# A top-p search shared by two engines: one halving handed from ScalarE to VectorE in the second of two steps, and a shorter verdict

## The diff under test

In the second step ScalarE makes 5 of the 11 halvings in place of 6, and VectorE 6 in place of 5. ScalarE's constants become immediate values inside its instructions. The factor 16384, by which the probabilities were scaled when they were split, goes into the exponential's bias, so `e` itself is scaled; one small step that divided it out again falls away. The verdict loses one reduction: four reductions read the transposed flags directly. In the second step the ties' mask is issued ahead of the register load that reads the verdict (and made again in `narrow`), and the mix of the product is placed behind the low half of the probabilities. In the first step the low half of the mix is placed ahead of the register load. The search's range `SEARCH` changes from log(20480) + 0.05 to log(20480 / 0.95).

```diff
@@ -34,10 +34,10 @@
...
 
-SEARCH = math.log(N / (1.0 - P_TOP)) + 0.05
+SEARCH = math.log(N / (0.95 * (1.0 - P_TOP)))
 STEPS = 22
 HALVINGS = (6, 11)
-SCALAR_HALVINGS = (3, 6)
+SCALAR_HALVINGS = (3, 5)
 KB = 1024
@@ -133,7 +133,7 @@
...
 
-SHARES, SHARE_STEPS = 15, 11
+SHARES, SHARE_STEPS = 14, 10
 
@@ -862,14 +862,12 @@
...
     ratios = factors[:, 0:STEPS]
-    inv_norm = factors[:, 32:32 + NT]
+    inv_norm = [factors[:, 32 + k:33 + k] for k in range(2)]
     wide = factors[:, 48:96]
-    first_inverse, minus_one, half_nodes = (factors[:, 22 + k:23 + k] for k in range(3))
-    steps_up = [factors[:, 25 + k:26 + k] for k in range(SCALAR_HALVINGS[s])]
     scalar_steps, all_steps = SCALAR_HALVINGS[s], HALVINGS[s]
     vector_steps = all_steps - scalar_steps
-    act_links, dve_links = 5 * scalar_steps + 1, 3 * vector_steps + (21 if first_step else 37)
-    narrow_links = 4 * (STEPS + 1 - all_steps) + 7 + SHARES + 2 * first_step
+    act_links, dve_links = 5 * scalar_steps + 1, 3 * vector_steps + (19 if first_step else 34)
+    narrow_links = 4 * (STEPS + 1 - all_steps) + 7 + SHARES + (2 if first_step else 1)
     top8, sums8, cross8 = wide[:, 0:8], wide[:, 8:16], wide[:, 16:24]
@@ -994,27 +992,27 @@
...
                 dve.wait_ge(max_chain, t + 1)
-                dve.tensor_scalar(of(lane, NEG_MAX), of(lane, MOST), -1.0, None, ALU.mult).then_inc(maxed, 1)
+                dve.tensor_scalar(of(lane, NEG_MAX), of(lane, MOST), -1.0, math.log(AT_SCALE), ALU.mult, ALU.add).then_inc(maxed, 1)
 
...
                 dve.wait_ge(p_high, t)
-                dve.scalar_tensor_tensor(halves[:, 1, :], spare, AT_SCALE, halves[:, 0, :], ALU.mult, ALU.subtract).then_inc(p_low, 1)
+                dve.tensor_tensor(halves[:, 1, :], spare, halves[:, 0, :], ALU.subtract).then_inc(p_low, 1)
 
...
 
-            def finish_product(t):
+            def finish_product(t, lane):
 
...
                     dve.wait_ge(a_high, t - 1)
-                    dve.scalar_tensor_tensor(a_halves[:, 1, :], ps_a, column(inv_norm, t - 2), a_halves[:, 0, :],
+                    dve.scalar_tensor_tensor(a_halves[:, 1, :], ps_a, inv_norm[lane], a_halves[:, 0, :],
                                              ALU.mult, ALU.subtract).then_inc(a_low, 1)
...
                     dve.wait_ge(z_kept, t - 1)
-                    dve.scalar_tensor_tensor(result, ps_a, column(inv_norm, t - 2), result, ALU.mult, ALU.add).then_inc(mixed, 1)
+                    dve.scalar_tensor_tensor(result, ps_a, inv_norm[lane], result, ALU.mult, ALU.add).then_inc(mixed, 1)
 
@@ -1045,17 +1043,17 @@
...
                         row_max(t + peek, 1 - lane)
-                    if exists(t, -2):
-                        finish_product(t)
                 if here:
...
                 if first_step and exists(t, -2):
-                    finish_product(t)
+                    finish_product(t, lane)
                 if exists(t, -1):
                     low_of_probs(t)
+                if not first_step and exists(t, -2):
+                    finish_product(t, lane)
                 if here:
@@ -1065,10 +1063,11 @@
...
                     narrow_to_eight(chain, lane, e, target)
-                if first_step and exists(t, -2):
+                if here:
+                    decide(t, chain, lane, e, target)
+                elif first_step:
                     low_of_mix(t)
                 if here:
-                    decide(t, chain, lane, e, target)
                     assert chain.n == dve_links, (chain.n, dve_links)
@@ -1084,7 +1083,6 @@
...
                     chain.count(dve.reciprocal(w_inv, w))
-                    chain.count(dve.tensor_scalar(near, target, 1.0 - 2e-6, None, ALU.mult))
                     chain.link(dve.scalar_tensor_tensor(spare, e, w, e, ALU.is_ge, ALU.mult, accum_out=sl))
@@ -1098,39 +1096,40 @@
...
                     chain.count(dve.scalar_tensor_tensor(flags[:, 0:1], w, 1.5, surplus, ALU.mult, ALU.is_lt))
-                    chain.link(dve.reciprocal(norm, sl))
+                    chain.count(dve.reciprocal(inv_norm[lane], sl))
+                    chain.wait()
                     chain.link(dve.transpose(flags_t, flags))
-                    chain.link(dve.tensor_reduce(worst, flags_t, AXIS.X, ALU.max))
                     for k in range(4):
-                        chain.count(dve.tensor_scalar(quarter[0:1, k:k + 1], worst[32 * k:32 * k + 1, :], 1.0, None, ALU.mult))
+                        chain.count(dve.tensor_reduce(quarter[0:1, k:k + 1], flags_t[32 * k:32 * k + 1, :], AXIS.X, ALU.max))
                     chain.wait()
                     chain.link(dve.tensor_reduce(verdict, quarter[0:1, :], AXIS.X, ALU.max))
-                    chain.count(dve.tensor_scalar(column(inv_norm, t), norm, 1.0 / AT_SCALE, None, ALU.mult))
+                    if exists(t, -2):
+                        low_of_mix(t)
                 else:
                     chain.count(dve.tensor_tensor(found, sl, sums8[:, 7:8], ALU.max))
-                    share(t, chain, target, 0)
+                    share(lane, chain, target, 0)
                     chain.wait()
-                    chain.count(dve.tensor_tensor(flags[:, 0:1], found, near, ALU.is_lt))
-                    share(t, chain, target, 1)
+                    chain.count(dve.tensor_scalar(flags[:, 0:1], found, 1.0 + 2e-6, target, ALU.mult, ALU.is_lt))
+                    share(lane, chain, target, 1)
                     chain.wait()
                     chain.count(dve.transpose(flags_t, flags))
-                    share(t, chain, target, 2)
-                    chain.wait()
-                    chain.count(dve.tensor_reduce(worst, flags_t, AXIS.X, ALU.max))
-                    share(t, chain, target, 3)
+                    share(lane, chain, target, 2)
                     chain.wait()
                     for k in range(4):
-                        chain.count(dve.tensor_scalar(quarter[0:1, k:k + 1], worst[32 * k:32 * k + 1, :], 1.0, None, ALU.mult))
-                    share(t, chain, target, 4)
+                        chain.count(dve.tensor_reduce(quarter[0:1, k:k + 1], flags_t[32 * k:32 * k + 1, :], AXIS.X, ALU.max))
+                    share(lane, chain, target, 3)
                     chain.wait()
                     chain.count(dve.tensor_reduce(verdict, quarter[0:1, :], AXIS.X, ALU.max))
-                    for step in range(5, SHARE_STEPS):
-                        share(t, chain, target, step)
-                        if step + 1 < SHARE_STEPS:
-                            chain.wait()
+                    for step in range(4, SHARE_STEPS):
+                        share(lane, chain, target, step)
+                        chain.wait()
+                    wait(dve, p_turned, 16 * t)
+                    dve.tensor_scalar(tied, spare, w, corr, ALU.is_equal, ALU.mult).then_inc(tie_found, 1)
                 missing = dve.value_load(verdict, min_val=0, max_val=1)
...
                     chain.wait()
+                    if not first_step:
+                        dve.wait_ge(tie_found, t + 1)
                     narrow(t, lane, e, target)
@@ -1139,9 +1138,7 @@
...
                 else:
-                    wait(dve, p_turned, 16 * t)
-                    dve.tensor_scalar(tied, spare, w, corr, ALU.is_equal, ALU.mult).then_inc(refined, 1)
-                    dve.wait_ge(refined, t + 1)
+                    dve.wait_ge(tie_found, t + 1)
                     dve.tensor_tensor(spare, spare, tied, ALU.add).then_inc(added, 1)
@@ -1166,15 +1163,16 @@
...
                 for step in range(SHARE_STEPS):
-                    share(t, chain, target, step)
-                    if first_step or step + 1 < SHARE_STEPS:
-                        chain.wait()
+                    share(lane, chain, target, step)
+                    chain.wait()
                 if first_step:
...
                     chain.count(dve.tensor_tensor(spare, spare, e, ALU.add))
+                else:
+                    chain.count(dve.tensor_scalar(tied, spare, w, corr, ALU.is_equal, ALU.mult))
                 assert chain.n == narrow_links, (chain.n, narrow_links)
 
-            def share(t, chain, target, step):
+            def share(lane, chain, target, step):
 
@@ -1199,22 +1197,14 @@
...
                 elif step == 9:
-                    chain.count(dve.reciprocal(norm, norm))
+                    chain.count(dve.reciprocal(inv_norm[lane], norm))
                     chain.count(dve.tensor_tensor(corr, frac, w, ALU.mult))
-                elif step == 10:
-                    chain.count(dve.tensor_scalar(column(inv_norm, t), norm, 1.0 / AT_SCALE, None, ALU.mult))
 
...
                     dve.memset(ratios[:, k:k + 1], halving(k))
-                for k in range(scalar_steps):
-                    enough, lacking = next_cut(k, all_steps)
-                    dve.memset(steps_up[k], 0.5 / enough + 0.5 / lacking)
-                dve.memset(half_nodes, N / 2.0)
-                dve.memset(minus_one, -1.0)
```

(23 more changed lines are left out.)

## The program it belongs to

```python
def adj_from_feats(Xa, W1, W2, W3):
    Q = Xa @ W1
    K = Xa @ W3
    logits = Q @ W2 @ K.T / TAU
    order = jnp.argsort(-logits, axis=1)
    vals = jnp.take_along_axis(logits, order, axis=1)
    probs = softmax(vals, axis=1)
    csum = jnp.cumsum(probs, axis=1)
    k_i = jnp.sum(csum < 0.9, axis=1) + 1
    keep = jnp.arange(n)[None, :] < k_i[:, None]
    masked = jnp.full_like(logits, -jnp.inf).at[rows, order].set(jnp.where(keep, vals, -jnp.inf))
    return softmax(masked, axis=1)
...
for s in range(2):
    A = adj_from_feats(Xa, W1, W2, W3)
    Xf = R @ Xf
    Xa = A @ Xa
    Z = Z + (Xf @ U1s[s] + Xa @ U2s[s])
```

## Where the time went without the edit

| | before |
|---|---|
| time, median of 3 runs | 2710.84 us (2708.36 to 2712.55) |
| the profiled execution's own time | 2714.19 us |
| its span in the trace | 2712.4 us |
| mean granted TensorE clock | 0.856 of full speed |
| busy in the span: TensorE / VectorE / ScalarE | 1912.8 / 1737.7 / 1544.7 us |
| second step's tiles, 1410 to 2155 us (745 us): TensorE / VectorE / ScalarE busy | 399.34 / 625.82 / 575.36 us |
| the same in one stretch of 50 us, 1700 to 1750 us | 34.03 / 41.17 / 47.76 us |
| first step's tiles, 755 to 1330 us (575 us) | 481.22 / 399.60 / 392.41 us |

### Profiler output for the unedited kernel

How to read it: one execution, slowest core, us unless ns; L and a number is a source line. 1 busy time by engine, 2 the same in 40 slices (tenths; PEclk the granted TensorE clock), 3 DMA queues, 4 the chain that set the end, 5 groups by cost and what they waited for, 6 DMA issues and landing times. The chain is left out here.

```text
span 2712.4 us, 29561 instructions
## 1 busy us (share of the span) xinstructions
PE 1912.8 (71%) x8651; PEld 795.8 (29%) x8651; DVE 1737.7 (64%) x2800; ACT 1544.7 (57%) x2102; POOL 161.4 (6%) x159
## 2 busy tenths in 40 slices
PE   4969999977538999999526575617656020999989
PEld 2532222223413344444202232202222000444434
DVE  3138999942568777776158888888888746505411
ACT  2437777731387777774399999829994013512200
POOL 0001111102100000000000000000000021001100
PEclk9979999989869999999757887858788565999999
DMA  5320001021123333333502212111212132421111
GB/s 208 125 75 0 32 1 31 1 74 46 37 63 75 74 73 73 74 78 77 188 12 48 50 35 56 29 23 33 57 38 44 27 138 107 200 78 32 27 32 39
DMA packets 253347, 170.15 MB, mean 63 GB/s; under 512 B 205032, under 2 KB 212072, under 8 KB 249000
## 3 DMA queue, kind: packets, MB, share of 16 engines
q1 hardware_dynamic: 252944, 168.41, 22.1%
q10 hardware_dynamic: 288, 0.52, 0.1%
HBM read 87.05 MB, written 30.47 MB: 43 GB/s over the span
## 5 line engine op out<-in xcount | busy, mean ns | idle before, releaser
L169 PE MATMUL banks<-arena 128*128 128x512 f16 (+1 forms) x2496 | 574.0, 392 | 276.4 <-DMA arena<-arena 234.4
L169 PEld LDWEIGHTS banks<-arena 128*128 128x128 f16 x2496 | 245.6, 103 | 621.9 <-DMA arena<-arena 257.4
L545 DVE SCALAR_TENSOR_TENSOR arena<-arena,scratch 128x1024 f32<-128x1024 f32 x256 | 312.7, 1284 | 38.3 <-ACT arena L522 38.3
L522 ACT ACTIVATE arena<-arena,scratch 128x1024 f32<-128x1024 f32 x256 | 273.1, 1138 | 94.5 <-PE banks L594 84.2
L588 PE MATMUL banks<-arena,scratch 128*64 128x512 f32 x1024 | 240.3, 609 | 33.5 <-DVE arena L545 26.8
L1260 ACT ACTIVATE scratch<-arena,norm,stats 128x2048 int8<-128x2048 f32 x112 | 234.5, 2094 | 3.7
L1258 ACT ACTIVATE scratch<-arena,norm,stats 128x2048 int8<-128x2048 f32 x112 | 234.0, 2089 | 2.3
L1338 PE MATMUL banks<-arena 128*128 128x512 f16 x1024 | 226.7, 380 | 0.0
L1025 DVE SCALAR_TENSOR_TENSOR scratch<-arena,norm 128x2048 int8<-128x2048 f32 x96 | 225.3, 2347 | 1.2
L1330 PE MATMUL banks<-arena,qk_weight 64*128 64x512 f32 x128 | 58.2, 1056 | 204.7 <-ACT arena L1280 195.5
L1286 ACT ACTIVATE arena<-arena 128x2048 f16<-128x2048 f32 x32 | 61.0, 1907 | 150.5 <-DVE arena L1145 145.7
(11 more groups left out here) (274 smaller groups left out, 2926.1 us busy)
## 6 DMA issues: line engine op xcount, KB each, us to landing
arena<-in_adj_t SPq DMA_DIRECT2D x16, 1024.0 KB, 4.8
arena<-in_adj SPq DMA_DIRECT2D x16, 1024.0 KB, 7.4
arena<-u_rows SPq DMA_DIRECT2D x4, 2048.0 KB, 9.8
x_rows<-arena SPq DMA_DIRECT2D x8, 1024.0 KB, 4.3
y_rows<-arena SPq DMA_DIRECT2D x32, 256.0 KB, 2.3
arena<-x_rows SPq DMA_DIRECT2D x2, 4096.0 KB, 17.8
arena<-in_x SPq DMA_DIRECT2D x4, 1024.0 KB, 14.1
arena<-in_x SPq DMA_DIRECT2D x1, 4096.0 KB, 16.4
```

What stands on the lines that cost most here:

```text
L169: last = pe.matmul(out, left(a, k), right(b, k), start=first and n == 0, stop=final and n == len(terms) - 1)
L522: act.activation(weights[:, slot * 4 + q, :], u_all[r % 2][:, q, :], ACT.Exp, bias=bias).then_inc(exp_done, 1)
L545: dve.scalar_tensor_tensor(w, w, d_at(m.dst_floor, t, quad * 4 + q), m.adj_t[:, t, half * HALF:(half + 1) * HALF], ALU.max, ALU.mult).then ...
```

## Expected

The prediction took ScalarE to set the second step's pace, then VectorE after the handover. Turns 28 us, plus 3.3 for the first tile, minus 2.8 for masks made twice: 28 us less, 2683 us, range 2625 to 2708.

## Measured

Run time went down by 0.55%.

The changed kernel takes 2695.88 us (2695.56 to 2697.45, 5 runs) against 2711.14 us, the median of 5 runs of the kernel before: a ratio of 0.9945, 95% interval [0.9935, 0.9956], 15 us less. Its profiled span is 2695.5 us against 2712.4.

The account below looks back on a forecast made before the run.

Parts of the forecast that it names:

- The first step's turns should not move: First step: its turns were forecast unchanged, adding nothing to the sum.
- The pace passes from ScalarE to VectorE in the second step: Second step: ScalarE would need about 36.5 us a turn, so VectorE, at 40.6 us, becomes the pacemaker.
- the halving cost VectorE: Second step: VectorE takes over one halving, adding 2.89 us to its turn.
- the 3.10 us of waiting before the mix: Second step: VectorE's wait for ScalarE's copy goes, as the mix moves behind other work and ScalarE starts the copy earlier.
- 1.8 forecast: Second step, VectorE's turn: about 1.3 us less, mask under the verdict's wait; about 0.5 less, shorter verdict, one share step fewer.
- The turn was forecast at 40.6 us: Second step, VectorE: 42.62 + 2.89 - 3.10 - about 1.3 - about 0.5; 2.0 us less in some 14 turns, 28 us.
- the forecast's own turn of 42.62 us: Second step before the change: time between two 128x2048 VectorE passes of one place, with two waits listed, 3.10 and 1.40 us.
- That this needs the handover: Second step: one halving of about 6.2 us leaves ScalarE, which sets the pace, so it would need about 36.5 us.
- The first tile's search: Second step, first tile: nothing hides its search, so moving a halving gives 6.2 - 2.9 = 3.3 us more.
- Two tiles fall back: Second step: two tiles take the long narrowing, about 55 us each, and make the mask twice, 1.4 us each.
- its larger uncertainty: Number of fallbacks: the search's range grows by 0.0013; one tile may drop out (2627 us) or join (2740 us).

## Afterwards

### Why the prediction was right in the sum and wrong in its parts

The forecast was 2683 us, 28 us less than before, all of it in the second step; 15 us were measured. That it lay in the range is luck: by the spans the shorter work gave about 75 us in place of 28, and a third tile in the fallback, which the forecast had left out of its sum, took 58 back.

Three kernels take the 15 us apart. The search's new range alone, put into the kernel before, leaves one tile in the fallback in place of two: 2656.1 us, 56 less (the kernel before took 2711.88 in those runs). The whole change but for the factor 16384 in the first step's exponential leaves the same one tile: 2587.87 us, another 68 less, and this is the shorter work (the 7 us that the 75 have more are an idle time of VectorE that this kernel has and the changed one has not). That factor brings two tiles more into the fallback: 2695.88 us, 108 more.

**The main cause of what the shorter work gave is the constants inside ScalarE's instructions.** With them read from memory again, and everything else of the change kept, the kernel took 2731.14 us against 2695.88: 35 us, more than twice the net gain. By the traces 24.4 of these lie in the first step, 1.8 ahead of the second step's first add and 6.9 behind it; these 6.9 are for the most part an idle time of VectorE that came back (5.2 us, last section) and not ScalarE's longer passes. Each 128x2048 pass of ScalarE with scale and bias from memory took 2.09 us; with the bias as an immediate value it took 2.00, with both 1.91 (before, then two groups of after):

```profile
L1260 ACT ACTIVATE scratch<-arena,norm,stats 128x2048 int8<-128x2048 f32 x112 | 234.5, 2094 | 3.7
```

```profile
L1249 ACT ACTIVATE scratch<-arena,stats 128x2048 int8<-128x2048 f32 x96 | 192.2, 2002 | 3.1
...
L1249 ACT ACTIVATE scratch<-arena 128x2048 int8<-128x2048 f32 x32 | 61.1, 1910 | 1.0
```

The Trainium skill, on the page "ScalarE: Activation LUTs", section "What ACT_TABLE_LOAD costs", gives about 93 ns for each operand that is read from memory; the trace agrees, 92 ns for each of the two.

**"The first step's turns should not move": wrong, and the largest miss among the gains.** The first step went from 584.8 to 558.1 us. Its limit is TensorE, but TensorE waits in each turn for a small ScalarE copy that stands in ScalarE's order behind two halvings. The forecast took the first step for TensorE's and left that wait out. Shorter passes cut it from 3.0 to 2.0 us, and then the product, 14.81 us in most turns, took 13.12 in most, with a granted clock of 1.00 in place of 0.88. Of the 26.7 us 24.4 are lost again when only the constants are returned to memory (582.5 us), so VectorE's shorter verdict had little part in it. Nor had an idle time of 5.2 us on VectorE in every third turn of before (25.9 us in 5 times): it is gone from the kernel with the constants in memory as well, whose first step is slow. That the shorter wait is what keeps the clock up was not tested by itself, and before the change both lengths of the product follow waits of 3.0 us.

**The pace passes from ScalarE to VectorE in the second step: right.** ScalarE's waits for VectorE's add went from 2 to all 16 tiles. The terms: the halving cost VectorE 2.90 us (2.89 forecast); the 3.10 us of waiting before the mix went; from the start of the last wide pass ahead of the verdict to the end of the mask it took 7.55 us (1660.19 to 1667.74) where it took 9.06 (1699.04 to 1708.10), 1.5 us less against 1.8 forecast. The mask does run under the read of the verdict. The turn was forecast at 40.6 us and measured at 39.65: the forecast's own turn of 42.62 us holds a third idle time, which it did not list, and which every second turn of before has (0.65 to 0.95 us):

```profile
1711.38 2.29 DVE L995 TENSOR_REDUCE stats<-banks 128x1 f32<-128x2048 f32 x1 [0.95 <-issue]
```

It went with the rest. Per turn that is 2.6 us and not 2.0 (42.26 in the median to 39.65).

**That this needs the handover: wrong.** The forecast let ScalarE's halving keep its 6.2 us. With immediates it takes 5.80 us, so six of them fit in a turn of 39.6 to 40.0 us as well. With the sixth halving given back to ScalarE the kernel took 2693.3 us against 2695.88, so the handover gains nothing. With the constants in memory and the handover kept the turns were 39.8 to 41.0 us. So with the shorter verdict kept, either measure without the other takes the turn from 42.3 to about 40 us, and the second one adds next to nothing, since the other engine then sets the pace. No run has either of them alone in the kernel before.

**The first tile's search:** 3.3 us forecast, 6.0 measured. The mis-sized term is again the halving on ScalarE: the five that are left became 0.37 us shorter each (6.17 to 5.80), 1.9 us. The verdict gave 0.8 more (from its first instruction to the add 6.07 us before, 5.23 after).

**"Two tiles fall back" stayed in the sum and was the costliest error: three did, 58 us more.** The forecast named the fallbacks as its larger uncertainty and priced a tile well (57 us forecast, 58 measured), but had only the search's range as a reason. The forecast said that a changed range may move a tile, and the range took tile 15 out, in the changed kernel (2755.24 us with the old range, 2695.88 with the new) and in the one before (2711.88 and 2656.1). The step that failed is that the factor 16384 inside the exponential was put at nothing: the forecast does not mention it. On paper it changes nothing, since it is divided out again. Taking it out of the first step alone left one fallback in place of three and 2587.87 us, 108 us less; taking it out of the second step left all three. Why the first step's scaling acts on the second step's tiles is argued, not shown. The exponential of x + log(16384) may be rounded otherwise than that of x, and with a largest entry of exactly 1, nodes that keep a single entry copy the same features bit for bit and tie exactly in the second step, and the eight-largest search passes over exact ties, but not over neighbouring values.

The Trainium skill's "ScalarE: Activation LUTs", section "Precision budgets (what AWS targets)", puts exp up to 165 units in the last place off on one interval; no run here measured the values.

So by the two traces the sum reads: -26.7 (first step), -1.9 (ahead of it, no more than traces differ there), -6.0 (first tile), -40 (turns), +58 (a third tile), -0.7 (the rest): -17 us, and 16.9 lie between the two spans. The 15 us of the medians hide a change that, without the factor in the first step's exponential, measured 2587.87 us, a ratio of 0.9546 to the kernel before.

### What to carry to other kernels

Before work is handed from one engine to another, see whether its instructions can be made shorter where they are: constants as immediate values did alone what the handover was meant for, and helped a step that had no handover. Where a kernel takes a data-dependent branch, count how often each version takes it before comparing anything else, and treat every change in how a value upstream of it is computed, also in an earlier stage, as a change of that count. An engine that is busy 84% of a stage (TensorE, 481 of 575 us) still has a wait that is worth asking after.

### What the runs showed of the hardware

The same loop can cost more at its turn-around when only code ahead of it changes. Before the change, every second turn of the second step began with an idle time for which the trace has no releaser; in the changed kernel it is gone; in the changed kernel without the factor 16384 in the first step's exponential, whose second step is the changed kernel's and whose first step has a little more VectorE code, it is back, at the same operation. VectorE's waits from 1410 to 2050 us, before and in that kernel:

```profile
DVE stats L995 <- issue: 4.2, 5, 1.0
```

```profile
DVE stats L995 <- issue: 5.5, 5, 1.3
```

Its turns are 39.8 and 40.8 to 41.0 us by turns, where the changed kernel has 39.65 throughout, and that is why two tiles of 58 us each gave 108 us and not 116. The packets of the instruction queue go along with it (before, changed, first step's factor out):

```profile
q14 instruction: 82, 0.67, 0.1%
```

```profile
q14 instruction: 31, 0.25, 0.0%
```

```profile
q14 instruction: 57, 0.47, 0.1%
```

The Trainium skill, "Runtime: NRT & Kernel Launch", section "Instruction fetch mechanics", says that a taken branch to code outside the window held by the sequencer has to fetch it first. The packets fit that. In the kernel with the first step's factor out, three packets of this queue lie in each of the stretches 1488 to 1495, 1568 to 1575 and 1649 to 1656 us, around adds with the idle time behind them, and none in 1528 to 1535 or 1609 to 1616 us, around adds without it; the changed kernel has none around its adds (1588 to 1595, 1628 to 1635 us). Which instructions they brought is not in the trace.
